# Spectral modes stored in two column parts, with the larger part of two quarters moved early

## The diff under test

The mode tile S and its image V hold, for each a, first sixteen column modes of all channels (512 words) and then the last four (128 words), in place of twenty together. For quarters 0 and 1, each of the eight transfers is divided: the part of 512 words is issued once ten of the fifteen copies are done (quarter 0 by SyncE, quarter 1 by ScalarE), the part of 128 words once all are done (half of each quarter by SyncE, half by ScalarE). Quarters 2 and 3 are loaded whole, as before, by SyncE. The next layer's first weights are issued by SyncE behind these two parts and no longer before the wait for the copies. The matmul of 320 columns of line 1014 becomes one of 256 and one of 64 columns, into the same places of PSUM.

```diff
--- before.py
+++ after.py
@@ -360,15 +360,21 @@
 
         def s_part(s, tt, a):
 
-            return s[:, a * 640:a * 640 + 640].rearrange("p (o y) -> p o y", o=CH)[:, :, 8 * tt:min(8 * tt + 8, MODES)]
-
-        def load_v(eng, l, qd, m):
+            w = 16 if tt < 2 else 4
+            return s[:, a * 640 + (512 if tt == 2 else 0):a * 640 + (640 if tt == 2 else 512)].rearrange(
+                "p (o y) -> p o y", y=w)[:, :, 8 * (tt % 2):8 * (tt % 2) + min(w, 8)]
+
+        def load_v(eng, l, qd, m, first=0, end=VI):
 
             o, jl, i, jh = qd // 2, qd % 2, m // 2, m % 2
             p0 = 8 * jh + (4 * o + 2 * i + jl if l else 4 * i + 2 * o + jl)
-            src = S[p0:p0 + 113:16, :].rearrange("p (a f) -> p a f", a=5)
+            src = S[p0:p0 + 113:16, :].rearrange("p (a f) -> p a f", a=5)[:, :, first:end]
             c0 = (4 * o + 2 * i + jl) * VI
-            eng.dma_start(V[64 * jh:64 * jh + KR, c0:c0 + VI], src).then_inc(v_loaded[qd], 16)
+            eng.dma_start(V[64 * jh:64 * jh + KR, c0 + first:c0 + end], src).then_inc(v_loaded[qd], 16)
+
+        def v_count(l, qd):
+
+            return (128 if qd < 2 else 64) * (l + 1)
 
 
 
@@ -798,7 +804,7 @@
                     for n in range(5):
                         spread(n)
                     for qd in range(QUADS):
-                        pool.wait_ge(v_loaded[qd], 64 * (l + 1))
+                        pool.wait_ge(v_loaded[qd], v_count(l, qd))
                     fold(l + 1, POOL_FOLDS)
 
 
@@ -822,6 +828,13 @@
                     sp.dma_start(cwb, t["cwb"][l]).then_inc(layer_w, 16)
                     sp.wait_ge(f2_ps, l * 12)
                     sp.dma_start(stage_last[0:64, :], t["sw"][l, 256:320]).then_inc(staged[2], 16)
+                sp.wait_ge(s_sb, l * 15 + 10)
+                for m in range(4):
+                    load_v(sp, l, 0, m, 0, 512)
+                sp.wait_ge(s_sb, l * 15 + 15)
+                for qd in range(2):
+                    for m in range(2):
+                        load_v(sp, l, qd, m, 512)
                 if l + 1 < LAYERS:
                     if l:
                         sp.wait_ge(w_spread, l * 13 - 4)
@@ -831,10 +844,7 @@
                         sp.wait_ge(w0_dve, 1)
                         sp.wait_ge(w0_act, 1)
                     sp.dma_start(stage, t["sw"][l + 1, 0:128]).then_inc(staged[0], 16)
-                sp.wait_ge(s_sb, l * 15 + 15)
-                for m in range(2):
-                    load_v(sp, l, 0, m)
-                for qd in range(1, QUADS):
+                for qd in range(2, QUADS):
                     for m in range(4):
                         load_v(sp, l, qd, m)
 
@@ -848,7 +858,7 @@
             sp.dma_start(tail_w, t["tail_w"]).then_inc(tail_loaded, 16)
 
             for qd in range(QUADS):
-                sp.wait_ge(v_loaded[qd], 64 * LAYERS)
+                sp.wait_ge(v_loaded[qd], v_count(LAYERS - 1, qd))
             sp.dma_start(fc_raw, t["fc_w"]).then_inc(fc_loaded, 16)
             for i in range(2):
                 c = slice(TOK // 2 * i, TOK // 2 * (i + 1))
@@ -1003,16 +1013,18 @@
                     half, jl, oh = n // 4, n % 4 // 2, n % 2
                     o, hh = divmod(half, 2)
                     if hh == 0 and oh == 0:
-                        pe.wait_ge(v_loaded[2 * o + jl], 64 * (l + 1))
+                        pe.wait_ge(v_loaded[2 * o + jl], v_count(l, 2 * o + jl))
                     if l or n >= 2:
 
                         pe.wait_ge(z_sb, 2 * (16 * l + (n if n >= 5 else max(n - 1, 0))))
                     for i in range(2):
                         for jh in range(2):
-                            q, c0 = slice(64 * jh, 64 * jh + KR), (4 * o + 2 * i + jl) * VI + 320 * oh
-                            out_z = bank(z_banks(n)[jh])[64 * i:64 * i + 64, :].rearrange("p (o y) -> p o y", y=32)[:, :, 0:MODES]
-                            m = mm(out_z, back_h[q, 64 * hh:64 * hh + 64], V[q, c0:c0 + 320].rearrange("p (o y) -> p o y", y=MODES),
-                                   start=True, stop=True)
+                            q, c0 = slice(64 * jh, 64 * jh + KR), (4 * o + 2 * i + jl) * VI
+                            out_z = bank(z_banks(n)[jh])[64 * i:64 * i + 64, :].rearrange("p (o y) -> p o y", y=32)
+                            for y0, w in ((0, 16), (16, 4)):
+                                first = c0 + 32 * y0 + 16 * w * oh
+                                m = mm(out_z[:, :, y0:y0 + w], back_h[q, 64 * hh:64 * hh + 64],
+                                       V[q, first:first + 16 * w].rearrange("p (o y) -> p o y", y=w), start=True, stop=True)
                     m.then_inc(z_ps, 1)
 
                 def channels(n):
@@ -1139,9 +1151,13 @@
                     act.wait_ge(staged[2], l * 16)
                     act.wait_ge(mix_ps, l * 15 + 3)
                     spread(12, by_act=True)
+                act.wait_ge(s_sb, l * 15 + 10)
+                for m in range(4):
+                    load_v(act, l, 1, m, 0, 512)
                 act.wait_ge(s_sb, l * 15 + 15)
-                for m in range(2, 4):
-                    load_v(act, l, 0, m)
+                for qd in range(2):
+                    for m in range(2, 4):
+                        load_v(act, l, qd, m, 512)
                 act.wait_ge(layer_w, l * 16 + 16)
                 for n in range(16):
                     act.wait_ge(o_ps, l * 32 + 2 * n + 2)
```

## The computation

```python
def _spectral_conv(x, w):
    B, Cin, H, W = x.shape
    x_ft = jnp.fft.rfft2(x, norm='ortho')
    out = jnp.einsum('bixy,ioxy->boxy', x_ft[:, :, :M1, :M2], w.astype(x_ft.dtype))   # M1 = M2 = 20
    out_ft = jnp.zeros((B, w.shape[1], H, W // 2 + 1), dtype=x_ft.dtype)
    out_ft = out_ft.at[:, :, :M1, :M2].set(out)
    return jnp.fft.irfft2(out_ft, s=(H, W), norm='ortho')

for sw, cw, cb in ((sw0, cw0, cb0), (sw1, cw1, cb1), (sw2, cw2, cb2), (sw3, cw3, cb3)):
    x1 = _spectral_conv(x, sw)
    x2 = jnp.einsum('bchw,oc->bohw', x, cw) + cb[None, :, None, None]
    x = _gelu(x1 + x2)
```

## The kernel as it stood

| what | value |
|---|---|
| time, median of 3 runs | 500.34 us (498.38 to 502.26) |
| the profiled execution | 498.23 us, span of its slowest core 496.4 us |
| TensorE busy | 432.7 us, 87% of the span |
| VectorE, ScalarE, GpSimd busy | 273.6, 200.8, 202.1 us |
| line 1014, matmuls | 512 records, 58.8 us busy |
| chain that ended last | PE 70%, DVE 17%, issue 5%, DMA 5% |
| mean granted clock of TensorE, by core | 0.903 to 0.923 |

### Profiler output for the unedited kernel

How to read it: one execution, slowest core, us unless ns; L and a number is a source line. 1 busy time by engine, 2 the same in 40 slices (tenths; PEclk the granted TensorE clock), 3 DMA queues, 4 the chain that set the end, 5 groups by cost and what they waited for, 6 DMA issues and landing times.

```text
span 496.4 us, 19701 instructions; the slowest of 8 cores (486.3 to 496.4 us)
## 1 busy us (share of the span) xinstructions
PE 432.7 (87%) x9185; PEld 296.1 (60%) x9185; DVE 273.6 (55%) x454; ACT 200.8 (40%) x295; POOL 202.1 (41%) x113
## 2 busy tenths in 40 slices
PE   5795999899599999985999799769999997969992
PEld 3461667899346679961666799537862222436571
DVE  3383577928365877564477836555510004674657
ACT  0250446651004468120345661004467766515531
POOL 2917099805924993096099802600000004240021
PEclk9596899899959999996899979969999999779987
DMA  8514100001330000025100000153000000000000
GB/s 172 120 63 140 50 4 6 8 4 29 113 130 4 4 9 5 4 83 145 44 4 4 9 3 3 39 147 137 4 4 2 1 0 0 1 0 0 2 0 21
DMA packets 10545, 18.85 MB, mean 38 GB/s; under 512 B 4536, under 2 KB 6112, under 8 KB 10336
## 3 DMA queue, kind: packets, MB, share of 16 engines
q1 hardware_dynamic: 7984, 16.22, 11.2%
q10 hardware_dynamic: 2384, 1.36, 1.3%
q0 software_dynamic: 96, 0.02, 0.1%
HBM read 10.78 MB, written 0.26 MB: 22 GB/s over the span
## 4 chain that ended last, share of the span: by engine, by line
PE 70%; DVE 17%; issue 5%; DMA 5%; ACTq 1%; ACT 1%; SPq 0%; DVEq 0%
PE ps L1044 12%; PE ps L1014 9%; PE ps L963 8%; PE ps L1029 8%; PE ps L945 6%; PE ps L1087 6%; PE ps L998 4%; DMA modes<-modes 4%; PE ps L1073 3%; DVE arena L1249 3%; PE ps L1024 2%; DVE arena L1176 2%; DVE arena L297 2%; PE ps L429 2%; PE ps L913 2%
## 5 line engine op out<-in xcount | busy, mean ns | idle before, releaser
L1249 DVE STREAM_TRANSPOSE arena<-ps 128x512 f32<-128x512 f32 x128 | 83.1, 693 | 74.7 <-PE ps L1014 74.7
L1151 ACT ACTIVATE arena<-ps,arena 128x1024 f32<-128x1024 f32 x64 | 71.1, 1114 | 127.8 <-PE ps L1044 127.6
L297 POOL TENSOR_TENSOR modes<-arena 128x1024 f32<-128x1024 f32 x36 | 86.6, 2443 | 49.4 <-ACT arena L1151 47.6
L1044 PEld LDWEIGHTS ps<-arena 64*64 64x64 f32 x4096 | 78.9, 141 | 33.4 <-issue 28.4
L1044 PE MATMUL ps<-arena 64*64 64x64 f32 x4096 | 78.1, 226 | 1.4 <-issue 1.3
L1014 PE MATMUL ps<-modes,arena 40*64 40x320 f32 x512 | 58.8, 543 | 22.4 <-DMA modes<-modes 17.3
L945 PE MATMUL ps<-arena 128*64 128x80 f32 x1536 | 59.2, 242 | 7.5 <-DVE arena L1176 6.4
L945 PEld LDWEIGHTS ps<-arena 128*64 128x64 f32 x1536 | 58.1, 146 | 8.4 <-DVE arena L1176 6.8
L1133 ACT ACTIVATE modes<-ps 128x320 f32<-128x320 f32 x96 | 45.6, 480 | 19.1 <-PE ps L945 13.6
L1029 PE MATMUL ps<-arena 64*64 64x512 f32 x384 | 53.1, 616 | 0.0
L358 POOL TENSOR_TENSOR modes<-arena 128x1024 f32<-128x1024 f32 x12 | 22.3, 1894 | 64.2 <-PE ps L963 64.2
(11 more groups left out here) (160 smaller groups left out, 492.7 us busy)
## 6 DMA issues: line engine op xcount, KB each, us to landing
modes<-modes SPq DMA_DIRECT2D x56, 100.0 KB
arena<-sw SPq DMA_DIRECT2D x8, 640.0 KB, 5.2
arena<-tail_w SPq DMA_DIRECT2D x1, 1804.5 KB, 9.6
modes<-sw SPq DMA_DIRECT2D x3, 320.0 KB, 4.0
modes<-modes ACTq DMA_DIRECT2D x8, 100.0 KB
arena<-x SPq DMA_DIRECT2D x16, 48.0 KB
arena<-x ACTq DMA_DIRECT2D x2, 192.0 KB, 5.6
arena<-x SPq DMA_DIRECT2D x2, 192.0 KB, 6.8
```

The lines of the kernel that those rows point to most:

```text
L297: ops.tensor_tensor(fold_buffer(u, q).rearrange("p (h w) -> p h w", w=32), src[:, 0], src[:, 1], ALU.subtract if odd else ALU.add).then_in ...
L1044: m = mm(bank(OUT_PAIRS[n % 3] + i)[cols, 64 * h:64 * h + 64], z_row(n // 4, a ^ i, z0)[q], back_w[q, q], start=False, stop=h == 7)
L1151: nc.scalar.activation(dst, src, ACT.Gelu, bias=cb if l else cb_raw[:, 0:1]).then_inc(x_ready, 2)
L1249: nc.vector.transpose(z_place(half, jh, jl, oh), bank(z_banks(n)[jh])).then_inc(z_sb, 1)
```

## Expected

Bound by the chain from last copy through quarter 0's issue and landing to the first inverse matmul; 500.3 - 7 (landing) - 7 (clock) + 3 (split) gives about 489.5 us, range 480 to 499.

## Timing with the edit

Change in run time: +1.9%.

The kernel takes 510.45 us (median of 4 runs, 508.46 to 511.55), against 501.10 us for the kernel before in the same comparison: a ratio of 1.019, 95% interval 1.013 to 1.025. The forecast was 489.5 us. In this document a time is the median of all runs, and a ratio with its interval is that of the fast runs: in some runs the cores of one die have a lower clock, and the kernel takes up to 8% longer. The profiled execution has a span of 509.7 us on its slowest core; the eight cores span 492.4 to 509.7 us, before 486.3 to 496.4.

The account below looks back on a forecast made before the run.

Parts of the forecast that it names:

- Where the change acts: Chain ending each of four mixing stages: last copy, issue of quarter 0, landing, first inverse matmul; wait 17.3 us.
- The landing of quarter 0: Wait behind mixing: first inverse matmul at 226.5 instead of 228.27, 1.8 us earlier in each layer, 7 us in all.
- the issue: Transfers behind the last copy: SyncE needs 0.79 us for each; quarter 0 issued by about 224.4, not 224.0.
- The clock: Ramp behind the wait: with some 2.5 us idle, full clock may hold, counted in half of the layers, 7 us.
- The split of the matmul: Each inverse matmul of 320 columns becomes 256 and 64: some 0.05 us for each of 64 groups, 3 us cost.
- The way to the other side: Inverse groups: 64-column matmul holds up others, 0.25 us a group, 16 us, clock still falls: 509 us; slower 0.08.

## Afterwards

### Why the prediction was wrong

- **Where the change acts.** Right: the wait of TensorE for the transfers of quarter 0 stood behind each of the four mixing stages, 17.3 us of idling on the slowest core, and the early part left some 3 us before the last copy in three layers (in layer 0 the tenth copy ends only 1.6 to 1.9 us before the last).
- **The landing of quarter 0, forecast 1.8 us earlier in each layer, 7 us in all.** This step failed. The waits fell from 24.4 to 23.1 us in all: in layer 0 they rose by 0.9, in the others they fell by 0.8, 0.2 and 1.3. The term that was too small is the issue. The forecast had quarter 0 issued in full 2.0 us behind the last copy and landed 2.1 us after that. The means over the cores and layers are 3.15 us (4.5 in layer 0, 2.5 to 2.8 in the others) and 2.2 us. The issue of the first parts of two quarters still holds the queues: the last one of quarter 0 starts 2.1 us behind the last copy, where it started 0.9 us behind it before. With quarter 0 alone in two parts it starts 0.9 us behind the copy again, the landing after its end takes 2.0 us, and the waits fell to 16.1 us, more than the 7 us of the forecast. So the first part of quarter 1 took that gain away. But quarter 1 whole then came late: TensorE waited 6.0 us a core for it and the later quarters, the inverse stretches grew by 4.9 us, and the kernel took 504.6 us.
- **The clock, forecast at full in half of the layers, 7 us.** This step failed too. In all four layers of all eight cores of the changed kernel part of the inverse stretch ran at half clock, and the half-clock time of these stretches went only from 41.4 to 40.4 us. The forecast took one layer of one core, where the clock fell some 2.5 us into the idle stretch, for the rule. In the same trace of the kernel before, in 13 of the 32 cases the clock fell to half before that idle stretch had begun, at the end of the mixing. On core 0 in the second layer, between 127.0 and 128.5 us, the mean granted clock is 0.69, and in the whole mixing stage there TensorE never idled for more than 0.77 us at a stretch. With quarter 0 alone early it fell in the last layer of core 0 where TensorE never idled for more than 2.02 us at a stretch; in the two stretches of 2 us up to and around the fall it was busy for 0.58 and 0.81 us. So a shorter wait did not keep the clock up; what part the idling and the thin work around it have in the fall was not separated. The Trainium skill, "TensorE: Matmul & The Clock Gate", section "Part 1: The HAM clock gate", says that the gate follows how busy the array has been, and that activity releases the throttle. The trace agrees: the clock came back in the steady groups behind the ramp (between 250 and 252 in the third layer of the changed kernel), not at the first matmul.
- **The split of the matmul, forecast at 3 us.** This is the step that turned the sign. The split alone, on the kernel before, took 510.1 us, 1.7% more, and the inverse stretches went from 174.3 to 181.6 us, so the term is 7.3 us in these stretches and 8.9 us in the time. The changed kernel with the matmul whole took 498.6 us. The forecast had the even pace right (0.05 us for a group; the median step from group to group went from 2.36 to 2.40 us) and left out that single groups would be held up: the mean step grew by 0.11 us, 6.4 us over 60 steps, and from the fourth step of a layer on, 3 to 8 steps on each core took over 2.8 us, where there was none before.
- **The main cause, shown.** The changed kernel is slower because each inverse matmul became two, which gives TensorE 1,024 more instructions (matmul records and weight loads) in the four inverse stretches, and the transfers that bring its instructions come too late for that pace. It isn't the short matmul: halves of 160 columns cost as much (1.5%). It isn't the array: waits that were already fulfilled, 512 instructions without any work, brought the same kind of stall, 12.6 us of them on the slowest core, and 4.6% more time. In the changed kernel the stalls look like this (timeline of TensorE in layer 0, idle before in brackets):

```profile
72.13 0.35 PE L1056 MATMUL ps<-arena 64*64 64x64 f32 x7 [0.76 <-issue]
...
79.82 0.41 PE L1056 MATMUL ps<-arena 64*64 64x64 f32 x13 [0.34 <-issue]
...
87.55 0.53 PE L1056 MATMUL ps<-arena 64*64 64x64 f32 x21 [0.42 <-issue]
...
95.10 0.95 PE L1056 MATMUL ps<-arena 64*64 64x64 f32 x48 [0.84 <-issue]
```

  They come about every 7.7 us, and where they are seen in layer 0 they are 256 matmul records apart, which is 512 instructions with their loads, or two transfers of the instruction queue: it made 76 instead of 72, four for the 1,024 instructions. The delivery itself is in the traces. All 44 stalls of over 0.25 us on the eight cores of the changed kernel, and all 143 of the kernel with the fulfilled waits, ended 1.2 to 1.6 us after one of these transfers had landed. In the steady part, the fourth to the twelfth group of each layer, the transfers come every 3.62 us in the median, where the groups would use 256 instructions in 3.49 us (an estimate: 176 instructions for 2.40 us); before, it was 3.83 us for 3.78. Two things stay open: why the transfers come further apart with the fulfilled waits (4.31 us), and how the rest of the 6.5 us divides, as the stalls over 0.25 us sum to 3.2 us a core against 1.5 before.
- **The way to the other side was named, with the wrong mechanism.** The forecast also gave a time of 509 us, for the case that the 64-column matmul holds up the other parts of the array, at 16 us, and the clock still falls. The clock did fall, but that the time came near is luck: the split cost about half of the 16 us, the 7 us from an earlier landing, which this sum keeps, were 1.3, and with two halves of 160 columns the loss is the same, so no short matmul is needed for it.
- **The head.** In the profiled execution the stretch ahead of the first mixing is 2.6 us longer than before, 32.7 us in the mean of the cores. It was 31.4 to 32.8 us in all the experiments, also where the time was less than before. From core to core it moves with TensorE's waits for the first loads: 3.0 us of waits and 32.0 us on one core of the changed kernel, 7.2 and 35.8 us on the slowest. No run separates the change's part in it, and it is not needed for the cause: with the split alone the inverse stretches by themselves grow by 7.3 us.

### What to carry to other kernels

Count instructions as well as columns: where TensorE already needs about 68 matmuls and weight loads each us, as here (160 for 2.36 us), a split that keeps the columns still costs. Such a cost shows as idle time of TensorE that no engine and no transfer of data ends, at a fixed distance in the stream of instructions. When a transfer is moved ahead of its last part, move only what the next reader needs: whatever is put in front on the same queues delays that last part (its issue started 2.1 us behind the last copy instead of 0.9). But what is left behind must still come in time: with quarter 0 alone early, the waits for the later quarters took most of the gain. And don't count on a shorter wait to keep the clock up if the work around it is thin; look at the clock ahead of the wait and on the ramp behind it, on all cores. Quarter 0 alone early with the matmul whole was not run.

### What was unexpected of the hardware

- The transfers that bring TensorE's instructions, 256 at a time, can be too slow for it: they came every 3.62 us where the groups would use them up in 3.49, and each of the stalls over 0.25 us (44 on eight cores, 143 with the waits) ended 1.2 to 1.6 us after one of them had landed.
- Waits on a count that has long been reached cost nothing by themselves (groups at 2.36 us), but 512 of them on TensorE made the kernel 4.6% slower, through stalls of up to 1.3 us on the slowest core, twelve of them at the same places of the instruction stream on all eight cores. The instruction transfers then came every 4.31 us.
- The clock of TensorE fell to half with no idle stretch over 2.02 us ahead of it, when the matmuls around it came in turns with VectorE's work (busy 0.58 and 0.81 us of 2 us each, up to and around the fall). In the kernel before it fell in 13 of 32 cases before the idle stretch behind the mixing had begun.
- With two queues issuing at the same time, a transfer took 0.84 us to issue on SyncE (6.71 us for 8) and 0.89 on ScalarE (7.09 us for 8), against 0.79 where SyncE mostly issued alone, each in one layer of the slowest core.
